# Norms in one VectorE instruction, a down product in two stages, ten idle groups and a new order of stages

**Profiler page.** The page is one execution under the profiler, slowest core; times in us unless marked ns, Lnnn a source line. Parts: engine busy times, 40 slices in busy tenths (PEclk is TensorE's granted clock), DMA queues, the critical chain, the costliest instruction groups (busy, mean ns, idle before and its releaser), DMA issues. The chain is left out here.

```text
span 112.3 us, 1884 instructions; the slowest of 8 cores (110.6 to 112.3 us)
## 1 busy us (share of the span) xinstructions
PE 94.0 (84%) x579; PEld 64.5 (57%) x579; DVE 80.8 (72%) x232; ACT 68.5 (61%) x189; POOL 47.4 (42%) x60
## 2 busy tenths in 40 slices
PE   0954999995879699899999998789999996977880
PEld 0313794562346338548566755447776775856770
DVE  2352553989899494967689887897598998959621
ACT  4286001756677989989999997979725247223200
POOL 6100003601946199493921806440426659272500
PEclk9996569999999999999999999999999999999998
DMA  1889999100000000000000000000000000010111
GB/s 20 243 216 288 287 309 298 66 13 14 2 0 6 3 0 0 6 0 0 0 0 6 0 0 0 3 0 6 0 0 6 0 0 0 0 41 0 41 47 41
DMA packets 4766, 5.51 MB, mean 49 GB/s; under 512 B 451, under 2 KB 4099, under 8 KB 4756
## 3 DMA queue, kind: packets, MB, share of 16 engines
q1 hardware_dynamic: 4756, 5.38, 17.1%
HBM read 4.85 MB, written 0.46 MB: 47 GB/s over the span
## 5 line engine op out<-in xcount | busy, mean ns | idle before, releaser
L408 POOL TENSOR_TENSOR wn<-wf,w_scale 128x512 f32<-128x512 f32 (+2 forms) x8 | 9.6, 1220 | 14.6 <-DVE wf L645 14.6
L1074 PE MATMUL bank<-idle 128*128 128x512 bf16 x45 | 13.4, 436 | 2.8 <-DVE idle L465 2.8
L403 POOL TENSOR_TENSOR wn<-wf,w_inv 128x512 f32<-128x512 f32 (+2 forms) x8 | 8.5, 1084 | 16.5 <-DVE w_inv L636 16.5
L1040 PE MATMUL bank<-wgu_hi,fx_hi 128*113 128x512 f32 (+1 forms) x24 | 9.5, 394 | 0.3 <-DVE fx_lo L746 0.2
L1074 PEld LDWEIGHTS bank<-idle 128*128 128x128 bf16 x45 | 4.8, 110 | 8.4 <-DVE idle L465 2.8
L1040 PE MATMUL bank_a<-wd_hi,fh_hi 128*113 128x256 f32 x24 | 7.1, 294 | 2.6 <-DVE fh_lo L791 2.0
L1040 PE MATMUL bank<-wgu_hi,fx_lo 128*113 128x512 f32 (+1 forms) x24 | 9.0, 376 | 0.0
L1040 PE MATMUL bank<-wgu_lo,fx_hi 128*113 128x512 f32 (+1 forms) x24 | 9.0, 375 | 0.0
L450 POOL TENSOR_TENSOR h_quot<-h_hid,hb_inv 113x704 f32<-113x704 f32 (+2 forms) x5 | 6.6, 1332 | 5.1 <-DVE hb_inv L773 3.7
L1141 PE MATMUL bank<-wqk_sb,x_t 128*113 128x512 f32 x16 | 7.7, 606 | 1.1 <-DVE rope_n L668 0.6
L457 POOL TENSOR_TENSOR h_deq<-h_code,hb_scale 113x704 f32<-113x704 f32 (+2 forms) x5 | 5.8, 1157 | 4.7 <-DVE h_code L785 2.5
(11 more groups left out here) (193 smaller groups left out, 271.7 us busy)
## 6 DMA issues: line engine op xcount, KB each, us to landing
wp_sb<-in_wp SPq DMA_DIRECT2D x2, 384.0 KB, 7.7
wf<-in_wgu SPq DMA_DIRECT2D x1, 768.0 KB, 11.5
wf<-in_wdown SPq DMA_DIRECT2D x1, 704.0 KB, 10.2
wf<-in_wgu SPq DMA_DIRECT2D x1, 640.0 KB, 9.9
wqk_sb<-in_wqk_t SPq DMA_DIRECT2D x1, 512.0 KB, 8.7
out<-res SPq DMA_DIRECT2D x4, 112.0 KB
px<-in_patches SPq DMA_DIRECT2D x2, 216.0 KB
hx<-in_txt SPq DMA_DIRECT2D x4, 77.0 KB
```

The costliest lines, as they stand in the source:

```text
L403: pool.tensor_tensor(blocks(wn[:, pieces[n]], BLK), blocks(wf[:, pieces[n]], BLK), spread(w_inv[:, piece_blocks(n)], BLK), ALU.mult).then_ ...
L408: pool.tensor_tensor(blocks(wn[:, pieces[n]], BLK), blocks(wf[:, pieces[n]], BLK), spread(w_scale[:, piece_blocks(n)], BLK), ALU.mult).the ...
L1040: last = pe.matmul(dst, a(k), w(k), start=(n == 0), stop=(n == len(passes) - 1))
L1074: pe.matmul(warm_ps, idle_16[:, 0:P], idle_16[:], start=True, stop=True)
```

**Timings so far.**

| what | value |
|---|---|
| time, median of 3 runs | 114.47 us (114.28 to 114.54) |
| the profiled execution: time, span of its slowest core | 114.02 us, 112.3 us |
| spans of the eight cores | 110.6 to 112.3 us |
| TensorE busy | 94.0 us (84%), 579 matmuls |
| VectorE busy | 80.8 us (72%), 232 instructions |
| ScalarE busy | 68.5 us (61%), 189 instructions |
| GpSimd busy | 47.4 us (42%), 60 instructions |
| idle matmuls | 45, 13.4 us |

**Reference program.**

```python
patches = x.reshape(B, C, h, P, w, P).transpose(0, 2, 4, 3, 5, 1).reshape(B, h * w, P * P * C)
y = _layernorm(patches, ln1_g, ln1_b)
y = einsum('bnd,de->bne', y, Wp) + bp
h = concatenate([_layernorm(y, ln2_g, ln2_b), txt], axis=1)

def layernorm(x):                          # no gain, no bias
    mu = mean(x); var = mean(square(x - mu))
    return (x - mu) * rsqrt(var + 1e-5)

# attention, x = layernorm(h), 8 heads in 16 half heads of 16
q = apply_rotary(rmsnorm(x @ Wq.T)); k = apply_rotary(rmsnorm(x @ Wk.T)); v = x @ Wv.T
attn = softmax(causal(q @ k.T / sqrt(16)))
attn = attn[:, :, 0] - lam * attn[:, :, 1]     # lam = exp(lq1.lk1) - exp(lq2.lk2) + LAMBDA_INIT
h = h + (layernorm(attn @ v) * (1 - LAMBDA_INIT)) @ Wproj.T

# feed-forward, x = layernorm(h), INTER = 704
def fp4_quant_dequant(x):                  # in blocks of 16
    scale = maximum(max(abs(xb)) / 6, 1e-12)
    return GRID[searchsorted(MID, abs(xb / scale))] * sign(xb) * scale
def fp4_linear(x, w):
    return fp4_quant_dequant(x) @ fp4_quant_dequant(w).T
h = h + fp4_linear(silu(fp4_linear(x, w_gate)) * fp4_linear(x, w_up), w_down)
```

**Modification.** The norm ahead of the attention (`x_norm`), the one ahead of the feed-forward layer (`fx_norm`) and that of patch tile 0 (`patch_norm`) move from ScalarE to VectorE: one instruction subtracts the mean and multiplies by the inverse root, and the small instructions that made shifts for them are gone. Patch tile 1 keeps its shift and its pass on ScalarE. `down(s)` of the first three sequences waits once for all chunks; that of the last is called as two stages, the first four chunks and the other two. There are ten idle groups in place of fifteen, at other places. The lists of all five engines are new. Cut to its core:

```diff
-            def patch_bias(i):
-                dve.wait_ge(on.early_rooted, i + 1)
-                dve.tensor_scalar(px_bias[i][0:PR], px_mean[i][0:PR, 0:1], px_rstd[i][0:PR], -(1.0, math.sqrt(PD))[i], ALU.mult,
+            def patch_bias():
+                dve.wait_ge(on.early_rooted, 2)
+                dve.tensor_scalar(px_bias[1][0:PR], px_mean[1][0:PR, 0:1], px_rstd[1][0:PR], -math.sqrt(PD), ALU.mult,
                                   ALU.mult).then_inc(on.patch_biased, 1)
 
-            def ln_bias(s):
+            def patch_norm():
+                dve.wait_ge(on.early_rooted, 1)
+                dve.tensor_scalar(pn[0][0:PR], px[0:PR, 0, :], px_mean[0][0:PR, 0:1], px_rstd[0][0:PR], ALU.subtract,
+                                  ALU.mult).then_inc(patch_normed[0], 1)
+
+            def x_norm(s):
                 dve.wait_ge(on.norm_rooted, s + 1)
-                dve.tensor_scalar(in_shift[s][0:T], in_mean[s][0:T, 0:1], in_rstd[s][0:T], -1.0, ALU.mult,
-                                  ALU.mult).then_inc(on.ln_biased, 1)
-
-            def out_bias(s):
+                after(dve, on.x_turned, s - 1)
+                dve.tensor_scalar(xn[s % 2][0:T], hx[s][0:T], in_mean[s][0:T, 0:1], in_rstd[s][0:T], ALU.subtract,
+                                  ALU.mult).then_inc(on.x_normed, 1)
+
+            def fx_norm(s):
                 dve.wait_ge(on.norm_rooted, NSEQ + s + 1)
-                dve.tensor_scalar(out_shift[s][0:T], out_mean[s][0:T, 0:1], res_rstd[s][0:T], -1.0, ALU.mult,
-                                  ALU.mult).then_inc(on.out_biased, 1)
+                after(dve, on.x_quoted, s - 1)
+                dve.tensor_scalar(xa[s % 2][0:T], h2[s][0:T], out_mean[s][0:T, 0:1], res_rstd[s][0:T], ALU.subtract,
+                                  ALU.mult).then_inc(on.fx_normed, 1)
 
...
-            def patch_norm(i):
-                act.wait_ge(on.patch_biased, i + 1)
-                act.activation(pn[i][0:PR], px[0:PR, i, :], ACT.Identity, bias=px_bias[i][0:PR],
-                               scale=px_rstd[i][0:PR]).then_inc(on.patch_normed, 1)
+            def patch_norm():
+                act.wait_ge(on.patch_biased, 1)
+                act.activation(pn[1][0:PR], px[0:PR, 1, :], ACT.Identity, bias=px_bias[1][0:PR],
...
-            def x_norm(s):
-                act.wait_ge(on.ln_biased, s + 1)
-                after(act, on.x_turned, s - 1)
-                act.activation(xn[s % 2][0:T], hx[s][0:T], ACT.Identity, bias=in_shift[s][0:T],
-                               scale=in_rstd[s][0:T]).then_inc(on.x_normed, 1)
...
-            def fx_norm(s):
-                act.wait_ge(on.out_biased, s + 1)
-                after(act, on.x_quoted, s - 1)
-                act.activation(xa[s % 2][0:T], h2[s][0:T], ACT.Identity, bias=out_shift[s][0:T],
-                               scale=res_rstd[s][0:T]).then_inc(on.fx_normed, 1)
...
-            def split3(dst, a_hi, a_lo, w_hi, w_lo, chunks, before=None, at=0):
-
-                passes = [(a, w, k) for k in range(chunks) for a, w in ((a_hi, w_hi), (a_hi, w_lo), (a_lo, w_hi))]
+            def split3(dst, a_hi, a_lo, w_hi, w_lo, chunks, total=None):
+
+                passes = [(a, w, k) for k in chunks for a, w in ((a_hi, w_hi), (a_hi, w_lo), (a_lo, w_hi))]
                 for n, (a, w, k) in enumerate(passes):
-                    if before and n == at:
-                        before()
-                    last = pe.matmul(dst, a(k), w(k), start=(n == 0), stop=(n == len(passes) - 1))
+                    last = pe.matmul(dst, a(k), w(k), start=(k == 0 and n == 0), stop=(k + 1 == (total or len(chunks)) and n == len(passes) - 1))
                 return last
 
             def patch_turn(i):
                 if i == 0:
                     pe.wait_ge(on.ident_ready, 3)
-                pe.wait_ge(on.patch_normed, i + 1)
...
+            def product(s, chunks):
+                own = lambda tile: (lambda k: tile[s % 2][:].rearrange("p a n -> p (a n)")[:, k * T:(k + 1) * T])
+                return split3(down_ps, own(fh_hi), own(fh_lo), lambda k: wd_hi[:, k, :], lambda k: wd_lo[:, k, :], chunks, KI)
+
             def down(s):
                 if s == 0:
                     pe.wait_ge(on.wd_padded, 2)
-
-                pe.wait_ge(on.ht_low, 2 * s + 1)
-                own = lambda tile: (lambda k: tile[s % 2][:].rearrange("p a n -> p (a n)")[:, k * T:(k + 1) * T])
-                split3(down_ps, own(fh_hi), own(fh_lo), lambda k: wd_hi[:, k, :], lambda k: wd_lo[:, k, :],
-                       KI, lambda: pe.wait_ge(on.ht_low, 2 * s + 2), 3 * FIRST).then_inc(on.down_made, 1)
+                pe.wait_ge(on.ht_low, 2 * s + 2)
+                product(s, range(KI)).then_inc(on.down_made, 1)
+
+            def down_start():
+
+                pe.wait_ge(on.ht_low, 2 * NSEQ - 1)
+                product(NSEQ - 1, range(FIRST))
+
+            def down_rest():
+
+                pe.wait_ge(on.ht_low, 2 * NSEQ)
+                product(NSEQ - 1, range(FIRST, KI)).then_inc(on.down_made, 1)
 
             return named(locals())
 
 
...
         def sync_program(sp, s):
-            s.load_lambdas(); s.load_patches(1); s.load_patches(0); s.load_columns(); s.load_tokeniser(1)
-            s.load_tokeniser(0); s.load_down(); s.load_text(3); s.load_text(0); s.load_basis(); s.load_rows()
-            s.load_projection(); s.load_text(1); s.load_values(); s.load_text(2); s.load_qk(); s.load_gate_up(1)
+            s.load_lambdas(); s.load_patches(0); s.load_patches(1); s.load_columns(); s.load_rows()
+            s.load_tokeniser(1); s.load_tokeniser(0); s.load_down(); s.load_text(0); s.load_text(1); s.load_text(2)
+            s.load_text(3); s.load_basis(); s.load_values(); s.load_qk(); s.load_projection(); s.load_gate_up(1)
             s.load_gate_up(0); s.place_tokens(0); s.place_tokens(1); s.store(0); s.store(1); s.store(2); s.store(3)
 
...
         def vector_program(dve, s):
             s.lambda_products(); s.fixed_columns(); s.patch_sums(); s.patch_moments(); s.lambda_dots()
-            s.lambda_difference(); s.lambda_sum(); s.patch_check(0); s.patch_check(1); s.patch_root(0)
-            s.patch_root(1); s.patch_bias(0); s.patch_bias(1); s.patch_gain(0); s.patch_gain(1); s.w_maxima(0)
+            s.patch_check(0); s.patch_check(1); s.patch_root(0); s.patch_root(1); s.patch_bias()
...
-            s.token_check(0); s.token_root(0); s.token_shift(0); s.ln_sums(0); s.token_shift_all(0); s.ln_moments(0)
-            s.w_round(0); s.token_check(1); s.ln_check(0); s.token_root(1); s.ln_root(0); s.ln_bias(0); s.w_round(1)
...
+            s.token_check(0); s.token_root(0); s.token_shift(0); s.token_check(1); s.ln_sums(0); s.token_root(1)
+            s.ln_moments(0); s.token_shift_all(0); s.w_round(0); s.ln_check(0); s.token_shift(1); s.ln_root(0)
+            s.x_norm(0); s.token_shift_all(1); s.w_round(1); s.w_codes(0); s.w_codes(1); s.ln_sums(1); s.ln_moments(1)
...
-            act.preload_act_table_set("natural_log_exp_and_others"); s.patch_mean(); s.patch_square(); s.patch_log(0)
-            s.patch_log(1); s.patch_guess(0); s.patch_guess(1); s.lambda_exp(); s.patch_square_guess(0)
-            s.patch_square_guess(1); s.minus(); s.patch_norm(0); s.patch_norm(1); s.rows_copy(); s.token_log(0)
-            s.token_guess(0); s.token_square_guess(0); s.token_log(1); s.w_magnitude(0); s.token_guess(1)
-            s.token_square_guess(1); s.lambda_copy(); s.w_magnitude(1); s.ln_log(0); s.ln_guess(0)
-            s.ln_square_guess(0); s.x_norm(0); s.x_copy(0); s.wv_copy(); s.projection_copy(); s.squares(0)
-            s.ln_log(1); s.ln_guess(1); s.ln_log(2); s.ln_guess(2); s.ln_square_guess(1); s.ln_square_guess(2)
...
+            act.preload_act_table_set("natural_log_exp_and_others"); s.minus(); s.patch_mean(); s.lambda_exp()
+            s.patch_square(); s.patch_log(0); s.patch_log(1); s.patch_guess(0); s.patch_square_guess(0)
+            s.patch_guess(1); s.patch_square_guess(1); s.patch_norm(); s.rows_copy(); s.token_log(0); s.lambda_copy()
+            s.token_guess(0); s.token_square_guess(0); s.token_log(1); s.token_guess(1); s.token_square_guess(1)
+            s.w_magnitude(0); s.ln_log(0); s.ln_guess(0); s.ln_square_guess(0); s.w_magnitude(1); s.projection_copy()
+            s.x_copy(0); s.wv_copy(); s.squares(0); s.ln_log(1); s.ln_guess(1); s.qk_log(0); s.ln_square_guess(1)
...
-            s.warm(0); s.warm(1); s.warm(2); s.warm(3); s.patch_turn(0); s.patch_turn(1); s.warm(4); s.tokenise()
-            s.warm(5); s.spread_rows(); s.token_turn(0); s.token_turn(1); pe.wait_ge(on.rows_copied, 1)
-            s.spread_lambda(); s.turn_projection(); s.warm(6); s.warm(7); pe.wait_ge(on.token_gained, 2)
-            s.masks(0, 1); s.warm(8); s.warm(9); s.turn_values(); s.x_turn(0); s.qk(0); pe.wait_ge(on.wv_copied, 1)
-            s.warm(10); s.v(0); pe.wait_ge(on.wproj_copied, 1); s.w_turn(0); s.x_turn(1); s.masks(0, 0); s.w_minus(0)
```

(94 more changed lines are left out.)

68 lines of the change are left out of this document (8 added, 60 removed).

**Estimate beforehand.** TensorE was taken to bound the middle, a chain the start; 1.3 us gained there, 1.0 counted to the end, plus 0.3 from ScalarE, less about 0.2 for worse-fitting orders, gave 113.4 us, range 112.2 to 115.0 us.

**After the run.** The kernel now needs 0.68% more time.

The changed kernel takes 114.98 us (median of 19 runs), the kernel before 114.24 us (19 runs); the ratio is 1.0068, with a 95% interval of 1.0042 to 1.0095. It is slower by 0.7%. Six of the 19 executions of the changed kernel (116.6 to 117.5 us) and three of the kernel before (121.0 to 122.4 us) were slow ones; the medians hold them, the ratio doesn't. The profiled execution took 114.53 us (114.02 us before).

A forecast was written before the change was run, and what follows sets the result against it.

The forecast's parts named there:

- local gains of 1.1 us: Whole kernel: 1.0 us counted from the start, 0.3 us from ScalarE, less about 0.2 us for orders that fit worse.
- its strongest rival: TensorE's clock falls again between 20 and 35 us, doubling some 2.5 us of products: 115.7 us; all slower outcomes 0.18.
- The first norm and the token turn: Start: sequence 0's norm in one VectorE instruction gives 0.4 us; row spread and idle group leaving the token turn, 0.4 us.
- Patch norms on two engines: Start: two patch norms, 1.95 us in a row on ScalarE, run at once; some 0.5 us reaches the tokeniser.
- A lighter ScalarE: Almost full ScalarE loses eight passes of 0.6 us: 0.3 us gained, less about 0.2 us for orders that fit worse.
- The split of the last down product: End of the kernel: moves nothing; both parts follow the same two turns, and the last 2.39 us of products remain.

**Why the prediction was wrong.**

The forecast was 113.4 us, faster; the measured time is 114.98 us, 0.7% slower than the kernel before. Times of single stages below are from profiled executions, one of each kernel.

- **The main cause: TensorE's clock falls a second time, because the idle groups ahead of the first norm are gone.** In the changed kernel TensorE was busy for 1.0 of the 4 us from 22 us (3.3 us before) and stood still for 2.99 us in front of the first turn of normalised rows. On four of eight cores the granted clock then dropped to 0.5 (1.2 GHz) from about 26.1 to 29.6 us, and the query and key product took 3.49 us in place of 1.94 us. With four idle groups put back there and nothing else changed, the fall was gone on all cores and the kernel took 114.09 us, 0.9997 of the kernel before where the changed kernel stands at 1.0068. With four such groups taken out of the kernel before, in its old order and with its norms on ScalarE, it took 115.60 us, 1.0122, and all eight cores had the second fall. So the loss of 0.7% is the groups'; neither the new order nor the norms on VectorE is needed for it. The other four cores of the changed kernel waited as long (2.98 to 3.00 us) and stayed at 2.4 GHz; they are the four with the long tokeniser, and what spares them is open. The Trainium skill's page "TensorE: Matmul & The Clock Gate", Part 1, calls the throttled clock the default state, which activity releases; the traces bear this out in part, with 1.2 GHz behind the unfilled wait on four cores of the changed kernel, and 2.4 GHz on all eight where idle matmuls fill it.
- **The step that failed: the sum put the clock at nothing.** The forecast added up local gains of 1.1 us and set no term against them for the fifteen idle matmuls that went. It did name this case as its strongest rival (a second fall between 20 and 35 us), but gave all slower outcomes together a chance of 0.18. The trace of before already showed the clock falling, at 9.3 us, inside a wait of 3.01 us, and the change took the filling away and left a wait of 2.99 us. The rival's price was too high: it was set at 2.5 us (which on top of 113.4 us makes 115.9 us, and not the 115.7 us written), and on a core that has the fall it was 1.6 us (4.5 us in place of 2.9 us from the first turn to the first squares). For the kernel as a whole it was 0.9 us, from 114.98 to 114.09 us with the four groups back: in the profiled execution of the changed kernel the cores without the fall, which had the long tokeniser, ended only 0.3 us earlier than those with it (110.2 and 110.6 us). The other 0.7 us, from 114.09 to 113.40 us, came back with the two idle groups of the start, as told below.
- **The first norm and the token turn: 0.8 us forecast, 0.7 us measured.** The norm took 0.41 us on VectorE in place of 0.60 us on ScalarE behind a shift, and the token turn followed its input directly. From the tokeniser's end to the first turn of rows it was 7.68 us after 8.37 us. Of the 0.7 us, 0.4 us is the token turn's and 0.3 us the norm's. This step held.
- **Patch norms on two engines: 0.5 us forecast at the tokeniser; 0.2 us measured in the mean, then lost.** The two patch norms took 1.03 us together in place of 1.95 us. The tokeniser began at 12.59 us after 12.98 us on the slowest cores, but at 12.48 us after 12.65 us in the mean of the eight cores of one execution each, a difference smaller than the cores' own spread; so the 0.5 us is not borne out. But one idle group fewer ahead of the tokeniser and one fewer between it and the patch turns went with a longer tokeniser: up to 6.1 us, against at most 5.0 us before. On one core the trace shows nearly all of it at 1.2 GHz (low from 10.5 to 17.4 us); on three others, which took as long, the clock was not recorded. The slowest end moved from 17.66 to 18.71 us. With two groups back at the start as well as the four in the middle the slowest end was 17.64 us and the kernel took 113.40 us, 0.9932 of the kernel before. That is the time forecast for the change, reached with sixteen idle groups and not ten, and partly by luck: the gain was 0.8 to 0.9 us and not 1.1 us, from a kernel before that now measured 114.27 us and not 114.47 us. With the two groups at the start alone the kernel took 114.95 us (1.0077), no faster than the changed kernel. The two intervals (0.9898 to 0.9966, and 0.9964 to 1.003 with the four groups alone) just touch, so the share of the start groups is less firmly measured than that of the middle ones.
- **A lighter ScalarE: 0.3 us forecast. Near in size only for the whole change, and not through the norms.** From the first squares to the last sum the changed kernel needs 80.9 us (81.1 us before): 0.2 us, where the forecast counted 0.3 us less 0.2 us. With the norms alone moved to VectorE in the old order a core without a further fall needed 92.8 us from the tokeniser's end, against 92.4 us, and the kernel took 115.14 us, 1.0084; its slowest core also had a fall of the clock from 33.2 us on and needed 93.7 us. The first scaling of queries and keys, on VectorE, came 14.3 us after the tokeniser's end against 14.1 us, though the product in front of it was 0.4 us earlier: the gain turned into a wait behind other work on VectorE's list. That this wait is also what made the rest of the stretch longer (81.9 us against 81.1 us) is likely, but not shown. With the new order the gain is kept: norms and order together need 91.5 us from the tokeniser's end where no second fall comes. Which of the moves in the new order does this wasn't tried.
- **The split of the last down product: nothing forecast, nothing measured.** The last 18 matmuls took 2.40 us after 2.39 us, at the same place in the chain of waits.

**What to carry to other kernels.**

An idle matmul is not free to remove because nobody waits for it: before taking one out, look at what TensorE does in the microseconds in front of the next heavy product, and price the case in which that product runs at half the clock. If a chain of small steps on other engines leaves TensorE with nothing to do, a shorter chain can be worth nothing until the gap is closed or filled, as here. And when work moves to an engine, read the new owner's list in that stretch: a result that is ready earlier is worth nothing if the next step stands behind other work on the same engine.

**What the runs showed of the hardware.**

- The cores of one execution don't share the clock's history. In one profiled run of the changed kernel one core had a first fall over nearly the whole tokeniser and no second (three more, by the length of their tokeniser, the same), and others a fall that overlapped it less and a second one; the last sums of the first kind ended at 109.3 to 110.2 us, those of the second at 110.3 to 110.6 us. The mean clock of a core says little about its time: cores 0 and 5, shown at 1.000 for want of early records, spanned 112.4 and 112.5 us, the cores at 0.955 112.6 to 112.8 us.

The cores of the changed kernel, span and mean granted clock:

```profile
core 0: 112.4 us, clock 1.000
core 1: 111.5 us, clock 0.969
...
core 3: 112.8 us, clock 0.955
```

- A VectorE instruction with one tensor operand (113x256, float32, in SBUF) that takes 0.41 us took 1.32 us when a GpSimd instruction of 1.12 us ran beside it, and 0.41 us again once it was moved ahead. In the changed kernel the norm of sequence 3 took 1.17 us beside the same GpSimd instruction. The Trainium skill's page "SBUF — State Buffer", section "Who interferes with whom", says that VectorE in some of its modes and GpSimd share a pair of SBUF ports and that the second of the two to issue blocks until the first is done. The trace agrees in the block: the norm ended 0.16 us after GpSimd's instruction. By the recorded starts it was VectorE that began first, by 0.04 us, and still waited; in this the trace differs from the page. In the changed kernel GpSimd had begun 0.09 us earlier, and the norm ended 0.14 us after it, as the page has it.
- What the block cost here is not separated. With it the kernel took 115.14 us (1.0084), and with the norm moved out of its way 115.33 us (1.0074); but the move also made the scaling of the first queries and keys 0.4 us later.
